# Block 1 of x loaded and multiplied ahead of the first weights in a conditioned mixture-of-experts kernel

**Profile.** The page is one execution under the profiler, slowest core; times in us unless marked ns, Lnnn a source line. Parts: engine busy times, 40 slices in busy tenths (PEclk is TensorE's granted clock), DMA queues, the critical chain, the costliest instruction groups (busy, mean ns, idle before and its releaser), DMA issues.

```text
span 92.7 us, 1327 instructions
## 1 busy us (share of the span) xinstructions
PE 88.4 (95%) x414; PEld 72.1 (78%) x414; DVE 72.5 (78%) x129; ACT 67.3 (73%) x119; POOL 43.8 (47%) x48
## 2 busy tenths in 40 slices
PE   5979999999999999999999999999999999999980
PEld 5957668886888877888888888888888888888970
DVE  0678899999559999962899969799786987799740
ACT  4257979874996849559888778778778778779500
POOL 4166999832019999755050550504514334325500
PEclk9999999999999999999999999999999999999999
DMA  1899920000000000169977655555555567600203
GB/s 42 225 279 311 354 111 0 0 7 0 0 0 0 4 0 0 32 243 272 334 263 198 213 202 182 201 190 175 203 194 174 201 186 209 220 0 0 113 3 110
DMA packets 7525, 12.64 MB, mean 136 GB/s; under 512 B 960, under 2 KB 2240, under 8 KB 7520
## 3 DMA queue, kind: packets, MB, share of 16 engines
q1 hardware_dynamic: 7232, 12.37, 41.1%
q10 hardware_dynamic: 288, 0.20, 0.7%
HBM read 11.45 MB, written 1.11 MB: 136 GB/s over the span
## 4 chain that ended last, share of the span: by engine, by line
PE 94%; DVE 1%; issue 1%; ACT 0%; POOL 0%; DVEq 0%; POOLq 0%
PE up_ps L584 13%; PE up_ps L588 13%; PE up_ps L585 12%; PE acc_ps L588 10%; PE acc_ps L585 10%; PE acc_ps L584 10%; PE misc_ps L588 3%; PE misc_ps L584 3%; PE misc_ps L585 3%; PE acc_ps L596 3%; PE acc_ps L770 2%; PE acc_ps L767 2%; PE acc_ps L766 2%; PE misc_ps L591 2%; PE acc_ps L591 1%; PE misc_ps L684 1%
## 5 line engine op out<-in xcount | busy, mean ns | idle before, releaser
L514 POOL TENSOR_TENSOR hid_lo<-hidden,hid_hi 128x512 fp32r<-128x512 f32 x20 | 25.9, 1296 | 38.8 <-ACT hid_hi L272 38.8
L584 PE MATMUL up_ps<-x_hi,up_hi 128*128 128x512 f32 x50 | 20.7, 414 | 0.0
L588 PE MATMUL up_ps<-x_hi,up_lo 128*128 128x512 f32 x50 | 19.8, 396 | 0.0
L585 PE MATMUL up_ps<-x_lo,up_hi 128*128 128x512 f32 x50 | 19.6, 392 | 0.0
L272 ACT ACTIVATE hid_hi<-hidden 128x512 fp32r<-128x512 f32 x28 | 17.5, 625 | 2.6 <-DVE hidden L352 2.5
L588 PE MATMUL acc_ps<-hid_hi,down_lo 128*128 128x512 f32 x40 | 15.8, 394 | 0.0
L585 PE MATMUL acc_ps<-hid_lo,down_hi 128*128 128x512 f32 x40 | 15.7, 392 | 0.0
L339 ACT ACTIVATE up_ps<-up_ps 128x512 f32<-128x512 f32 x20 | 11.6, 582 | 5.5 <-PE up_ps L588 5.5
L584 PE MATMUL acc_ps<-hid_hi,down_hi 128*128 128x512 f32 x40 | 15.6, 390 | 0.0
L352 DVE TENSOR_TENSOR hidden<-activated,up_ps 128x512 f32<-128x512 f32 x16 | 10.9, 681 | 2.5 <-ACT activated L301 1.3
L301 ACT ACTIVATE activated<-up_ps 128x512 f32<-128x512 f32 x16 | 9.5, 592 | 4.5 <-PE up_ps L588 3.7
(11 more groups left out here) (113 smaller groups left out, 147.4 us busy)
## 6 DMA issues: line engine op xcount, KB each, us to landing
gate_wide<-gate_dram SPq DMA_DIRECT2D x32, 256.0 KB, 3.2
out_blocks<-xy SPq DMA_DIRECT2D x3, 256.0 KB, 3.3
x<-x_blocks SPq DMA_DIRECT2D x2, 256.0 KB, 4.4
up_w<-w_up_routed SPq DMA_DIRECT2D x1, 512.0 KB, 6.4
down_w<-w_down_routed SPq DMA_DIRECT2D x1, 512.0 KB, 7.2
x<-x_halves SPq DMA_DIRECT2D x2, 128.0 KB, 2.4
up_w<-w_up_pairs SPq DMA_DIRECT2D x2, 128.0 KB, 3.0
x<-x_halves SPq DMA_DIRECT2D x1, 256.0 KB, 3.3
```

Source lines behind the costliest of these rows:

```text
L514: return nc.gpsimd.tensor_tensor(out, full, upper, ALU.subtract)
L584: nc.tensor.matmul(out, w_hi, v_hi, start=first, stop=False)
L585: nc.tensor.matmul(out, w_hi, v_lo, start=False, stop=False)
L588: return nc.tensor.matmul(out, w_lo, v_hi, start=False, stop=last)
```

**Starting point.**

| what | value |
|---|---|
| median of 3 runs | 95.14 us (94.81 to 96.51) |
| profiled execution | 94.61 us, its span 92.7 us |
| TensorE busy | 88.4 us (95% of the span) |
| VectorE, ScalarE, GpSimd busy | 72.5, 67.3, 43.8 us |
| chain that ended last | TensorE 94%, VectorE 1%, issue 1% |
| issue to landing, x block 1 (256 KB) | 3.3 us |
| issue to landing, up_w pairs (128 KB each) | 3.0 us (median of 2) |
| TensorE's waits over the span | for the zeros at the start 1.1 us; L634 for x1_hi 0.6 us |

**Task.**

```python
ys = cond / sqrt(128)
d = rsqrt((ys * ys) @ (weight * weight) + 1e-8)
x = x + ((x * ys[:, None, :]) @ weight) * d[:, None, :]     # "modulation"
# on x (2048 x 128), t = cond broadcast to tokens
shared = mean over 2 experts of (silu(x @ s_w1.T) * (x @ s_w3.T)) @ s_w2.T
s = sigmoid(concat(x, t) @ W_router.T)                      # 8 experts, best 2 of s + bias
routed = sum over 8 experts of (gelu(x @ r_w1.T) @ r_w2.T) * gate
x = x + (shared parts summed + routed) / 4
```

**Modification.** SyncE issues the load of x's block 1 ahead of the first pair of up weights. On GpSimd `modulate(1)` goes ahead of `up_low(0)`, and `modulate(3)` behind `up_low(2)`. On TensorE the modulation of block 1 goes from the middle of chunk 0's first half to the front of chunk 0.

```diff
@@ SyncE
             for h in range(2):
                 sp.dma_start(x[:, half(h)], in_dram(x_halves, h)).then_inc(in_x0[h], 16)
-            sp.dma_start(up_w[:, 0:2 * C], in_dram(w_up_pairs, 0)).then_inc(in_up_s[0], 16)
             sp.dma_start(x[:, tok(1)].rearrange("p (h c) -> p h c", h=2),
                          x_halves[2 * C:4 * C, :].rearrange("(h p) c -> p h c", h=2)).then_inc(in_x[1], 16)
+            sp.dma_start(up_w[:, 0:2 * C], in_dram(w_up_pairs, 0)).then_inc(in_up_s[0], 16)
             sp.dma_start(up_w[:, 2 * C:4 * C], in_dram(w_up_pairs, 1)).then_inc(in_up_s[1], 16)
@@ GpSimd
+            pool.wait_ge(ys_ready, 1)
+            pool.wait_ge(xy_dve, 2)
+            modulate(1)
             pool.wait_ge(up_hi_s, 1)
-            pool.wait_ge(xy_dve, 2)
             up_low(0)
-            pool.wait_ge(ys_ready, 1)
-            modulate(1)
             pool.wait_ge(up_hi_s, 2)
             pool.wait_ge(x1_lo_dve, 2)
             up_low(1)
             modulate(2)
-            modulate(3)
             pool.wait_ge(up_hi_s, 3)
             up_low(2)
+            modulate(3)
             up_low(3)
@@ TensorE, shared_up(0)
                 if n == 0:
+                    pe.wait_ge(xy_pool, 1)
+                    modulated(1)
                     pe.wait_ge(up_hi_s, 1)
                     for h in range(2):
...
-                        if h == 0:
-                            pe.wait_ge(xy_pool, 1)
-                            modulated(1)
                         pe.wait_ge(x1_lo_dve, h + 1)
```

**Effect.** Slower: a run takes 2.9% more time than it did.

| | before | changed |
|---|---|---|
| median of 4 executions each | 95.01 us (94.81 to 96.51) | 97.73 us (97.52 to 97.95) |
| profiled execution, its span | 94.61 us, 92.7 us | 97.69 us, 95.2 us |
| chunk 1 begins on TensorE | 9.20 us | 11.14 us |
| TensorE's wait for the logits | none | 0.50 us |

The ratio is 1.029, 95% interval 1.0267 to 1.0314: slower by 2.9%, where 94.85 us was forecast. Both kernels have executions of two kinds, a shorter and a longer by 1.7 to 1.9 us, and all four of the changed kernel behind the 1.029 were of the longer kind, against one of four of the kernel before.

The account below looks back on a forecast made before the run. TensorE was taken as the bound, busy practically without a break from chunk 1; chunk 0 at 2.25 in place of 2.50 us starts chunk 1 near 8.85, not 9.20, 0.35 us gained to the end: 94.85 us, range 94.3 to 95.5.

Parts of the forecast that it names:

- Block 1 lands near 5.4, its product runs about a microsecond earlier, and the weights are still in time: Block 1 of x, issued at 2.11; its 1.05 us product ends near 6.5; first weights land at 5.5, ahead of x1_hi.
- the strongest way to slower: 256 KB ahead of the weights push their landing past 5.9, delaying x1_hi and remainders; TensorE waits, time 95.6 us.
- The matmul starts near 6.6, chunk 0 then takes 2.25 us, and chunk 1 begins near 8.85: TensorE's start: block 1's matmul leaves chunk 0, which takes 2.25 in place of 2.50 us; chunk 1 previously began at 9.20.
- the forecast gain of 0.35 us: Chunk 1 on TensorE begins near 8.85 in place of 9.20 us, and the gain lasts to the end.
- The 0.25 us that were to be saved: In TensorE's chunk 0: one change of precision goes and the wait for x1's remainder is covered, about 0.25 us off 2.50.
- The one put down to the remainder: In TensorE's chunk 0 before the change: 0.24 us read as waiting for x1's remainder.
- "mostly" in the idle time ahead of chunk 0: Block 1's matmul, started near 6.6, runs mostly where TensorE waited 0.6 us for x1_hi ahead of 6.70.
- 95%: TensorE's share of the chain, cited for its being busy practically without a break from chunk 1 to the end.
- GpSimd waits for the third piece of weights, block 3's product ends ahead of its matmul, and nothing else moves: Later on GpSimd: block 3 is modulated after that wait, ending near 12.1 us; the gain lasts to the end.

**Why the prediction was wrong.**

Measured were 97.73 us against a forecast of 94.85 us with a range to 95.5. The main cause of the measured 2.9% is that TensorE worked at half rate, the rate of its lower clock, until 10.4 us (a late rise, where other executions have an early one, by about 6 us), so that chunk 1 (the second of the shared network's chunks) began at 11.14 in place of 9.20 us: 1.94 of the 2.5 us that the profiled span grew. The lower clock is inferred from durations; the profile's granted clock reads 1.00 throughout. The second cause is GpSimd's product of block 3 moved behind a remainder, which made TensorE wait 0.50 us for the logits. A third, of about 0.5 us, lies outside the profiled span and is unexplained. The last two are steady, the first isn't. Repeated unedited, the changed kernel took 95.5 to 96.1 us in four executions and 97.5 in two; by the four it is 0.9% slower than before (1.0039 to 1.0137), of which 0.33 us are in the span and 0.55 us outside it.

- **Block 1 lands near 5.4, its product runs about a microsecond earlier, and the weights are still in time.** Right: the product began at 5.21 in place of 6.20 us, the weights were split from 5.38 us, and the late landing of the weights, which was named as the strongest way to slower, didn't happen.
- **The matmul starts near 6.6, chunk 0 then takes 2.25 us, and chunk 1 begins near 8.85.** This is the step that failed most. Every duration in the sum was from rows at the higher clock, and the sum took that clock for granted, though in the trace of the kernel before a weight load takes 0.33 us at 4.29 and 0.21 at 4.71 us. In the profile of the changed kernel the matmul of block 1 took 2.08 us in place of 1.12, and chunk 1 began at 11.14 us. At the higher clock (with a small filler matmul between the two halves' modulations) the matmul began at 6.75 and chunk 1 at 9.13 us, so the forecast gain of 0.35 us was 0.07 us, the filler's own time included. Chunk 0 then took 2.38 us, not 2.25. The 0.25 us that were to be saved, one change of precision and a wait for x's remainder, were misread: both gaps of 0.24 us behind the full-precision matmul stayed. The one put down to the remainder wasn't a wait for it: with TensorE's order put back, where the remainder was ready 0.4 us before the load, the same two gaps are there. Nor would the matmul have run "mostly" in the idle time ahead of chunk 0, which ended at 6.70 us; from 6.6 us on it had 0.1 us of it.
- **The time before was taken as one value.** Its three times included one of 96.51 us. In 36 executions 25 lie at 94.70 to 95.51 us and 11 at 96.33 to 96.74 us. That spread was the sign of a second kind of execution, and the range left it out. Small slips beside it: 95.14 less 0.35 is 94.79, not 94.85, and 95% is TensorE's busy share, where the chain has 94%.
- **GpSimd waits for the third piece of weights, block 3's product ends ahead of its matmul, and nothing else moves.** The first half is right and the last is wrong. The check went only as far as the next matmul. GpSimd stood idle ahead of the remainder with no product to fill the time (2.41 us with the late rise, 0.42 us with the early one of the filler kernel), its later remainders began 0.5 us later against the chunks in both, VectorE's remainders that ran beside them took 3.38 us in place of 2.84, and TensorE, at 25.1 us, waited for VectorE's logit sum. With block 3's product put back alone, they took 2.64 us and the wait was gone; all six profiles with the new place have it (0.47 to 0.60 us), none of the three with the old place does.
- **What lies outside the span was taken as unchanged, without being named.** It grew by 0.5 us: time less span is 1.83 to 1.95 us in 42 executions with GpSimd's old order and 2.04 to 2.59 us in 41 with block 1's product ahead of the weights' remainder.

The loads exchanged alone make the kernel 0.4% slower (1.0022 to 1.0065), since GpSimd then takes the weights' remainder ahead of block 1's product and TensorE waits 0.40 us. With block 3's product back and all else changed it is 0.4% slower too (1.0017 to 1.0066). All of that is outside the span: the spans of its five shorter executions are 92.8 us in the mean, against 93.0 us in 22 of the kernel before. So inside the span there may be a gain of 0.2 us, about the size of the spans' own spread.

Open: what takes the 0.5 us outside the span, and what decides between the early and the late rise. Also open is whether the change makes the longer executions more frequent. They were 6 of 10 against 11 of 36 before, which chance allows, and one kernel with TensorE's order put back (1 of 6) doesn't decide it. With four more warming matmuls there was none in six executions, although the modulation started 0.84 us later; why isn't shown.

VectorE's slowing beside GpSimd agrees with the Trainium skill ("SBUF — State Buffer", "SBUF: two separate sides"), by which a VectorE operation with two SBUF inputs and a GpSimd operation that reads SBUF take turns at a port pair. Here a remainder of 128x512 took 0.67 us with GpSimd idle and up to 1.79 us beside it. The first of the two remainders ended 0.55 us after GpSimd's `down_lo` did in four profiles (at 17.11 against 16.56 us in the kernel before, at 19.59 against 19.04 in the changed one), so GpSimd's delay passes on in full.

**What to carry to other kernels.**

Ask of each duration in a sum at which clock it was measured, and look in the timeline for the moment at which like weight loads halve; if work is moved ahead of or near that moment, price it at both rates, and if the times before spread over more than one group, forecast and measure both. Follow a moved operation on a helper engine through its whole queue to the next join, not only to its own consumer: where it filled a wait, moving it delays all behind it. And compare the growth of the time with that of the span before a trace is taken for the whole account.

**What the runs showed of the hardware.**

- The rate of TensorE doubled in the profiles at about 4.7 us (one), later but by about 6 us (four), or past 10 us (four), in the last case with TensorE busy nearly without a break from 4.2 us on. The same program has executions 1.7 us apart, which fits the two; it was not profiled in both. The granted clock read 1.00 in all.
- At the lower clock the sequencer's gap at a change of precision was 0.52 us, at the higher 0.24 us, and eight weight loads of 64 columns took 0.93 against 0.54 us.
- A remainder of 128x512 on VectorE took 0.67 to 1.79 us by whether GpSimd worked beside it.
- The time outside the profiled span was 1.83 to 1.95 us with one order of GpSimd's work and 2.04 to 2.59 us with another.
